# Routed experts computed by tiles of one expert group, through rows scattered to DRAM

## The diff under test

The chunk loop keeps the 4 shared chunks. For the routed part each normalized token row is written twice to a DRAM tensor (`expert_rows`), once for each of its two expert groups, by an indirect transfer; the row carries the four combine weights of that expert group and the row number of its result. Slots within an expert group are counted on TensorE with a triangular matrix of ones. Groups 0 to 11 and 12 to 15 form two parts with regions of their own; padding rows fill the last tile of each. A table of at most 99 and 35 tiles (134, always all computed) gives for each tile the first row and the column of the expert group's weights. A tile of 128 rows is then read, transposed, multiplied with the gate and up weights of the four experts of its group (256 hidden columns), weighed, transposed again, multiplied with the down weights, and its result rows are scattered to a second DRAM tensor (`expert_results`). At the end both result rows of each token are read back and added to the residual. The choice of four experts uses the eight-maximum and match-replace operations in place of pairwise comparisons. The loops over groups and tiles are unrolled.

```diff
+TILES = (2 * TOK * A_GROUPS // P + 3, 2 * TOK * (GROUPS - A_GROUPS) // P + 3)
+TILE0 = (0, TILES[0])
+TILE_MAX = max(TILES)
+ALL_TILES = sum(TILES)
...
+BASE = tuple(tuple(EG * sum(REGION[:a]) + g * REGION[a] for g in range(EG)) + (DUMMY_ROW + 3 * P * a,)
+             for a in range(2))
+XS = 8
+BACK_TILE = 106
+ADD_TILE = 105
+STEPS = 24
...
+    rows_d = nc.dram_tensor("expert_rows", (SLOTS, ROW), F32, kind="Internal").ap()
+    results_d = nc.dram_tensor("expert_results", (2 * TOKENS + PADS * P, D), F32, kind="Internal").ap()
+    results = results_d[0:2 * TOKENS, :].rearrange("(k t p) d -> p k t d", k=2, p=P)
...
+        def load(i, u):
+            k = u % XS
+            row = sp.value_load(table[0:1, 0, bass.ds(8 * i + u, 1)], min_val=0, max_val=SLOTS - P)
+            need(sp, result_in[u % 2], 16 * (4 * i + u // 2 - 3))
+            sp.dma_start(xs[:, k, :], rows_d[bass.ds(row, P), :]).then_inc(tile_in[k], 16)
+
...
+        def fetch(g):
+            b = back_buffer(g)
+            reused = [x for x in range(g) if back_buffer(x) == b]
+            if reused:
+                sp.wait_ge(back_added, 2 * reused[-1] + 2)
+            for k, rows_in in enumerate(back_rows(b)):
+                sp.dma_start(rows_in, results[:, k, GT * g:GT * g + GT, :]).then_inc(back_in[b], 16)
+
+        def store(g):
+            sp.wait_ge(back_added, 2 * g + 2)
+            sp.dma_start(out_rows[:, GT * g:GT * g + GT, :], h[:, GT * g:GT * g + GT, :]).then_inc(stored, 16)
...
+        sp.wait_ge(tabled, 1)
+        sp.wait_ge(dummies_in, 48)
+        sp.wait_ge(pads_in[0], 64)
+        for k in range(2):
+            sp.wait_ge(scattered[k], 2 * GT * 16 * A_GROUPS // 2)
+        for t in range(ALL_TILES):
+            if t == TILES[0]:
+                sp.wait_ge(tabled, 2)
+                sp.wait_ge(dummies_in, 96)
+                sp.wait_ge(pads_in[1], 64)
+                for k in range(2):
+                    sp.wait_ge(scattered[k], 2 * GT * 16 * GROUPS // 2)
+            load(t // 8, t % 8)
+            if t >= BACK_TILE and (t - BACK_TILE) % 2 == 0 and (t - BACK_TILE) // 2 < A_GROUPS:
+                g = (t - BACK_TILE) // 2
+                if g == 0:
+                    for k in range(2):
+                        sp.wait_ge(result_in[k], 16 * ((TILES[0] + 1 - k) // 2))
+                fetch(g)
+                if g >= 2:
+                    store(g - 2)
+        store(A_GROUPS - 2)
+        store(A_GROUPS - 1)
+        for k in range(2):
+            sp.wait_ge(result_in[k], 16 * (ALL_TILES // 2))
+        for g in range(A_GROUPS, GROUPS - 1):
+            fetch(g)
+        store(A_GROUPS)
+        fetch(GROUPS - 1)
+        for g in range(A_GROUPS + 1, GROUPS):
+            store(g)
         sp.wait_ge(stored, 16 * GROUPS)
 
...
+        def scatter(g, parity, t):
+            for k in range(2):
+                at = bass.IndirectOffsetOnAxis(ap=slot_int[:, parity, k, t:t + 1], axis=0)
+                nc.gpsimd.indirect_dma_start(out=rows_d, out_offset=at, in_=rows[:, parity, k, t, :],
+                                             in_offset=None).then_inc(scattered[parity], 16)
+
...
+        def scatter_result(i, u):
+            need_before(pool, consts_set, 1, (result_out, 8 * i + u + 1))
+            at = bass.IndirectOffsetOnAxis(ap=xs[:, u % XS, ROW_AT:ROW_AT + 1].bitcast(I32), axis=0)
+            nc.gpsimd.indirect_dma_start(out=results_d, out_offset=at, in_=silu[:, u % 2, D:2 * D],
+                                         in_offset=None).then_inc(result_in[u % 2], 16)
+
...
+        def body(g, m, parity):
+            static = isinstance(g, int)
+            if not static or g > 0:
+                label(g - 1, 1 - parity)
+                need_before(pool, consts_set, 1, (slots_ready, g), (labelled, g))
+                scatter(g - 1, 1 - parity, 0)
+                scatter(g - 1, 1 - parity, 1)
+            if not static or g < GROUPS - 1:
+                root(g + 1)
+            if not static or g > 0:
+                scatter(g - 1, 1 - parity, 2)
+                scatter(g - 1, 1 - parity, 3)
...
+        def number(g):
+            pe.wait_ge(marked, g + 1)
+            a = part(g)
+            nc.tensor.matmul(slot_ps, before[:], group_on[:], start=True, stop=False, skip_group_check=True)
+            for t in range(GT - 1):
+                nc.tensor.matmul(slot_ps[:, t + 1:, :], ones[:],
+                                 group_on[:, t, :].unsqueeze(1).to_broadcast([P, GT - 1 - t, EG]),
+                                 start=False, stop=False, skip_group_check=True)
+            mm = nc.tensor.matmul(slot_ps, ones[:], count[:, a, :].unsqueeze(1).to_broadcast([P, GT, EG]),
+                                  start=False, stop=True, skip_group_check=True)
+            mm.then_inc(slots_done, 1)
+
...
+        def body(g, m, parity):
+            static = isinstance(g, int)
+            following = not static or g < GROUPS - 1
+            for p in range(SHARED):
+                c = CH_ROUTED + p
+                if p == 3 and following:
+                    turn_x(g + 1, 1 - parity, 0)
+                need(pe, silu_done, SHARED * g + p - 1)
+                up_or_gate(g, parity, c, gate_w, gate_ps[p % 2], first=(p == 0)).then_inc(gate_done, 1)
+                if p == 0:
+                    logits(g, parity)
+                need(pe, hid_done, SHARED * g + p - 1)
                 up_or_gate(g, parity, c, up_w, up_ps[p % 2]).then_inc(up_done, 1)
-                if p == 0 and not first:
-                    turn_combine(g)
-                if p == SHARED and first:
-                    spread(g, c)
-                if routes and p in at["turned"]:
-                    turn_x(g + 1, at["turned"].index(p))
-                if routes and p == at["logits"]:
-                    logits(g + 1, 1 - parity)
-                if routes and p == at["scores"]:
-                    turn_scores(g + 1)
+                if p == 2:
+                    number(g)
+                if p == 3 and following:
+                    turn_x(g + 1, 1 - parity, 1)
                 if p > 0:
                     down(g, p - 1)
-                elif not first:
...
+                elif not static or g > 0:
+                    down(g - 1, SHARED - 1)
+                if p == 0:
+                    turn_scores(g)
+                if p == 1 and static and g == A_GROUPS:
+                    pe.wait_ge(score_out, g + 1)
+                    sum_up(0)
...
+        def turn_tile(i, u):
+            t = 8 * i + u
+            pe.wait_ge(tile_in[u % XS], 16 * (i + 1))
+            need(pe, tile_lo, t - 1)
+            for k in range(KC):
+                mm = nc.tensor.transpose(tile_ps[u % 2][:, k * P:(k + 1) * P],
+                                         xs[:, u % XS, k * P:(k + 1) * P], ident[:])
+            mm.then_inc(tile_turned, 1)
+
+        def expert_column(i, u):
+            return pe.value_load(table[0:1, 1, bass.ds(8 * i + u, 1)], min_val=0, max_val=3 * D)
+
+        def gate_and_up(i, u, column):
+            t = 8 * i + u
+            pe.wait_ge(tile_lo, t + 1)
+            need(pe, product_done, t - 1)
+            at = (u % 2) * P
+            for k in range(KC):
+                for n, (a, b) in enumerate(PASSES):
+                    mm = nc.tensor.matmul(gate_ps[u % 2][:].rearrange("p (w n) -> p w n", w=2),
+                                          xT[:, 0, a, k, at:at + P], both_w[b][:, :, k, bass.ds(column, D)],
+                                          start=(k == 0 and n == 0), stop=(k == KC - 1 and n == 2))
+            mm.then_inc(both_done, 1)
...
+        def turn_mid(i, u):
+            t = 8 * i + u
+            pe.wait_ge(weighted, t + 1)
+            need(pe, mid_lo, t - 1)
+            for c in range(2):
+                mm = nc.tensor.transpose(up_ps[u % 2][:, c * P:(c + 1) * P],
+                                         hid[:, u % 2, D + c * P:D + (c + 1) * P], ident[:])
+            mm.then_inc(mid_turned, 1)
+
+        def result(i, u, column):
+            t = 8 * i + u
+            pe.wait_ge(mid_lo, t + 1)
+            need(pe, result_out, t - 1)
+            mid = (hid_hi, hid_lo)
+            whole = (ffn_hi, ffn_lo)
+            for c in range(2):
+                for n, (a, b) in enumerate(PASSES):
+                    mm = nc.tensor.matmul(out_ps[u % 2][:, 0:D], mid[a][:, u % 2, c * P:(c + 1) * P],
+                                          whole[b][:, bass.ds(2 * column + (DOWN_AT + c * D), D)],
+                                          start=(c == 0 and n == 0), stop=(c == 1 and n == 2))
+            mm.then_inc(result_done, 1)
...
+        def tile(i, u):
+            t = 8 * i + u
+            static = isinstance(i, int)
+            if static and t == TILES[0]:
+                pe.wait_ge(tabled, 2)
+            gate_and_up(i, u, expert_column(i, u))
+            if static and t == 0:
+                sum_up(1)
+                pe.wait_ge(table_step, TABLE_STEPS + 1)
```

(243 more changed lines are left out.)

536 lines of the change are left out of this document (269 added, 267 removed).

## The program it belongs to

```python
scores = sigmoid(xf @ router_w.T)                      # 16 experts in 4 groups of 4
sb = scores + correction_bias
group_scores = top_k(sb.reshape(S, 4, 4), 2)[0].sum(-1)
group_mask = ...top_k(group_scores, 2)                 # 2 of the 4 groups
topk_idx = top_k(where(mask, sb, -inf), 4)[1]          # 4 experts, all in those 2 groups
w = scores[topk_idx]; w = w / (w.sum(-1) + 1e-20)
combine = zeros((S, 16)).at[..., topk_idx].add(w)
shared_out = (silu(xf @ shared_gate_w.T) * (xf @ shared_up_w.T)) @ shared_down_w.T   # 512 wide
h = silu(einsum('sc,ech->esh', xf, gate_w)) * einsum('sc,ech->esh', xf, up_w)        # 64 wide per expert
routed = einsum('esh,ehc->sc', h * combine.T[:, :, None], down_w)
out = resid + shared_out + routed                      # xf is the layer norm of resid
```

## The kernel as it stood

| | |
|---|---|
| time, median of 3 runs | 1629.67 us (1628.3 to 1631.53) |
| the profiled execution: time, span | 1628.35 us, 1626.6 us |
| PE busy | 1537.8 us, 95% |
| PEld (weight loads) busy | 1309.7 us, 81% |
| DVE busy | 1243.3 us, 76% |
| ACT busy | 895.3 us, 55% |
| POOL busy | 212.6 us, 13% |
| hardware queue | 14.63 MB, 2.9% of 16 engines' span |
| granted TensorE clock, mean | 0.989 of full speed |

### Profiler output for the unedited kernel

How to read it: one execution, slowest core, us unless ns; L and a number is a source line. 1 busy time by engine, 2 the same in 40 slices (tenths; PEclk the granted TensorE clock), 3 DMA queues, 4 the chain that set the end, 5 groups by cost and what they waited for, 6 DMA issues and landing times.

```text
span 1626.6 us, 38512 instructions
## 1 busy us (share of the span) xinstructions
PE 1537.8 (95%) x11936; PEld 1309.7 (81%) x11936; DVE 1243.3 (76%) x4564; ACT 895.3 (55%) x2948; POOL 212.6 (13%) x286
## 2 busy tenths in 40 slices
PE   3999999999999999959999999999999999999998
PEld 2788888888888888747888888888888888888887
DVE  3799999999999999957777667667766766776664
ACT  2888888888888888833333332332333233333322
POOL 3222222222222222000000000000000000000000
PEclk9899999999999999979999999999999999999999
DMA  1000000000000000000000000000000000000000
GB/s 50 21 22 21 21 21 21 21 21 21 21 21 20 18 21 21 8 7 1 14 14 1 14 13 8 6 13 13 0 13 13 13 0 13 13 1 13 13 14 13
DMA packets 19358, 24.20 MB, mean 15 GB/s; under 512 B 3360, under 2 KB 17088, under 8 KB 19168
## 3 DMA queue, kind: packets, MB, share of 16 engines
q1 hardware_dynamic: 14176, 14.63, 2.9%
q0 software_dynamic: 5120, 8.92, 2.2%
HBM read 15.15 MB, written 8.39 MB: 14 GB/s over the span
## 4 chain that ended last, share of the span: by engine, by line
PE 50%; issue 4%; DVE 2%; DVEq 0%; POOL 0%; ACT 0%; POOLq 0%
PE out_ps L907 16%; PE gate_ps L894 15%; PE up_ps L894 15%; PE combine_ps L888 2%; PE misc_ps L865 1%; PE misc_ps L857 1%; DVE hid_lo L1103 0%; PE misc_ps L872 0%; PE misc_ps L880 0%; DVE h L1111 0%; DVE hid L1096 0%; DVE stats L961 0%; ACT hid_hi L1203 0%; DVE scaled L1088 0%; DVE beats L1057 0%
## 5 line engine op out<-in xcount | busy, mean ns | idle before, releaser
L639 ACT ACTIVATE probs<-probs,neg_max 128x128 f32<-128x128 f32 x1024 | 396.4, 391 | 26.3 <-DVE recip L464 20.3
L1203 ACT ACTIVATE hid_hi<-hid 128x512 fp32r<-128x512 f32 x192 | 121.3, 632 | 336.3 <-DVE hid L1096 336.3
L1198 ACT ACTIVATE silu<-gate_ps 128x512 f32<-128x512 f32 x192 | 114.7, 597 | 236.1 <-PE gate_ps L894 235.9
L894 PE MATMUL gate_ps<-xT,ffn_hi 128*128 128x512 f32 x768 | 242.0, 396 | 0.0
L894 PE MATMUL up_ps<-xT,ffn_hi 128*128 128x512 f32 x768 | 241.8, 396 | 0.0
L456 DVE CUSTOM_DVE_ANT_0 probs<-scores_ps,mask 128x128 f32<-128x128 f32 x1024 | 227.8, 281 | 10.0 <-issue 9.8
L907 PE MATMUL out_ps<-ffn_hi,hid_hi 128*128 128x256 f32 x768 | 221.3, 288 | 6.1 <-DVE h L1111 4.8
L907 PE MATMUL out_ps<-ffn_lo,hid_hi 128*128 128x256 f32 x768 | 214.8, 280 | 0.0
L907 PE MATMUL out_ps<-ffn_hi,hid_lo 128*128 128x256 f32 x768 | 214.7, 280 | 0.0
L639 ACT ACTIVATION_READ_ACCUMULATOR probs<-probs,neg_max 128x1 f32 x1024 | 194.5, 190 | 0.0
L1103 DVE TENSOR_TENSOR hid_lo<-hid,hid_hi 128x512 fp32r<-128x512 f32 x192 | 132.7, 691 | 60.4 <-ACT hid_hi L1203 50.1
(11 more groups left out here) (126 smaller groups left out, 2645.4 us busy)
## 6 DMA issues: line engine op xcount, KB each, us to landing
out<-h SPq DMA_DIRECT2D x16, 512.0 KB, 2.9
piece<-in_ffn_w SPq DMA_DIRECT2D x32, 144.0 KB
probs<-in_attn_w SPq DMA_DIRECT2D x1, 1024.0 KB, 5.3
emb_rows<-in_emb,idx_pair POOLq DMA_INDIRECT x64, 2.8
a_rows<-in_lora_a,idx_pair POOLq DMA_INDIRECT x64, 2.4
router_raw<-in_router SPq DMA_DIRECT2D x1, 128.0 KB, 2.0
expert_sel_raw<-in_sel SPq DMA_DIRECT2D x1, 128.0 KB, 2.3
ident<-in_ident SPq DMA_DIRECT2D x1, 64.0 KB, 2.2
```

Source lines behind the costliest of these rows:

```text
L639: last = nc.scalar.activation(probs[:, j, :], probs[:, j, :], ACT.Exp, bias=neg_max[:, j:j + 1], scale=-1.0, accum_out=sums[:, j:j + 1])
L894: mm = nc.tensor.matmul(ps[:], w[a][:, k, c * P:(c + 1) * P], xT[:, parity, b, k, :], start=(k == 0 and n == 0), stop=(k == KC - 1 and n = ...
L1198: nc.scalar.activation(silu[:, p % 2, :], gate_ps[p % 2][:], ACT.Silu).then_inc(silu_done, 1)
L1203: nc.scalar.activation(hid_hi[:, p % 2, :], hid[:, p % 2, :], ACT.Copy).then_inc(hid_hi_done, 1)
```

## Measured

Run time went up by 1.1%.

The changed kernel takes 1649.99 us (median of 4 runs, 1646.85 to 1650.91) against 1630.6 us of the kernel before: 1.0109 times as long, 95% interval 1.0094 to 1.0123. It is 1.1% slower. TensorE has less to do and is less busy, 1418.6 us (86% of the span) in place of 1537.8 (95%).

The account below looks back on a forecast made before the run. TensorE was taken to set the pace in the expert half: 1629.7 - 566 (routed chunks) + 409 (tiles) + 72 (group losses) + 28 (last read-back) + 12 (start and hand-over) = 1585 us, range 1490 to 1680.

Parts of the forecast that it names:

- the 25.8 forecast: Shared part of each of 16 groups: 21.3 us of work left after the routed chunks go, plus 4.5 us lost.
- the term for what each group loses: Shared part of each group: fitting all its routing there loses 4.5 us per group, 72 us in all.
- the lump: The 4.5 us lost per group, taken for VectorE's routing work and ScalarE's eight normalizing passes together.
- the eight scatters fit on GpSimd: Shared part of a group: eight scatters of normalized rows at 1.3 us each fit on GpSimd.
- VectorE, at 21 to 25 us: Shared part of a group: VectorE's routing comes to 21 to 25 us against about 20 us of TensorE work.
- The prediction's own way to the slow side: Register loads and operands stall TensorE: tile 3.6 us, group 26, kernel about 1675 us; chance of slower overall 0.26.
- the 3.05 forecast: Each of 134 tiles: 2.55 us of TensorE work plus 0.5 us for registers, 409 us in all.
- where 0.5 had been allowed: Each tile: an estimated 0.5 us for two register loads and twelve register-addressed operands on TensorE.
- A second rival: From the follow-ups, shared groups: VectorE sets the length, group above 28 us, kernel above 1610 us; no chance given.
- The routed chunks: Expert half: removing 8 chunks of 4.42 us in each of 16 groups saves 566 us, all on the path.
- The unshared tail: End of kernel: nothing covers the return of the last four groups, 20 us of transfers, 28 with waits.
- Start and hand-over: Start of the kernel and hand-over between stages: 12 us added.

## Afterwards

### Why the prediction was wrong

The prediction was 1585 us, 2.7% faster, and the kernel became 1.1% slower, 1650 us, inside the stated range of 1490 to 1680 us but on the other side of no change.

**The main cause.** The groups are held up by a ring through the two buffers of the normalized rows; a third buffer with earlier passes brought 89 us back. The shared part of a group takes 30.7 us, not the 25.8 forecast (21.3 of remaining work and 4.5 lost). 16 times that difference is 78 us, more than the whole 65 us by which the sum was off. The step that failed is the term for what each group loses once its routing has to fit beside four chunks: forecast at 4.5 us, 72 us in all, it measured 9.4 us, 150 in all. That step saw that ScalarE's eight normalizing passes stand ahead of the next transposes, but put them inside the lump and did not ask what they wait for. And "the eight scatters fit on GpSimd" was a statement about GpSimd's busy time alone. They fit, but they hold the buffer: the rows of group g+1 can be written only when the last scatter of group g-1 has landed. So there is a ring with one turn per group, 31.0 us in the trace: eight scatters on GpSimd, the last issued 10.6 us after the first, about 2.4 us until it has landed, 4.1 us of normalizing on ScalarE, 6.1 us for the transposes and the fourth chunk on TensorE, 6.9 us on VectorE to the last routing step, behind which the next eight scatters stand, and 0.8 us until they start. From 740 to 1206 us TensorE waits 70.0 us in 14 waits for those rows, and behind such a wait it runs about 6 us at half clock: the transposes, gate and up there take 5.8 us in place of 3.2.

**It is shown by what removed it.** A third row buffer together with passes that start one chunk earlier gave 1561.0 us, 89 us less than the changed kernel and 4.4% faster than the kernel before; the wait fell from 70.0 to 1.4 us, and a group to 25.6 us. That is close to the 25.8 us the prediction gave a group, but for other reasons, and so in part by luck: the prediction had VectorE, at 21 to 25 us, as what stretches a group, and VectorE was busy 16.8 us a group. What that kernel loses is, by an estimate from its trace from 718.3 to 1127.8 us, 2.4 us a group of waits of TensorE (38 us in all, 22.6 of them for the group choice) and 1.8 us of clock (0.93 granted), of which the prediction has no word. The third buffer alone gave 38 us, the earlier passes alone nothing that can be measured (1.0099 against 1.0109 of the time before, within the interval), and releasing the transposes after four of the eight passes 40 us. Filling the wait with useless products gave 23 us, 20 of them within the groups: that part of the loss is the clock, not the wait.

The Trainium skill, "TensorE: Matmul & The Clock Gate", What's actually happening, says that the throttled state is the default and that activity releases it. The trace of the changed kernel agrees: a granted clock of 0.51 from 952 to 958 us behind the idle stretch and 1.00 from 958 to 978 us. With the wait filled, the mean from 760 to 1110 us rose from 0.86 to 0.94.

**The rival.** The prediction's own way to the slow side was a tile of 3.6 us with a group of 26 us, which it put at about 1675 us, from register loads and register-addressed operands on TensorE. (With the 21.3 us of a group's remaining work, its own sum gives 1661.) That is not what happened: 71 tiles were issued 2.82 us apart, less than the 3.05 forecast. Register loads and register-addressed operands cost about 0.27 us a tile over the 2.55 us of products and transposes, where 0.5 had been allowed. A second rival, VectorE as the limit of a group, would have left 28 us or more per group with the ring removed; measured was 25.6.

**What held.** The routed chunks left the path with their 566 us, as far as an estimate can tell: without the ring TensorE was busy 367.6 us in 16 groups, and with about 27 us of that put down to the half clock, 21.3 us a group are left, as priced. A tile was 0.23 us cheaper than forecast (378 us for 134 against 409). The tiles still took 415 us: 25 of them were lost where results were read back beside them, which the prediction had priced only for the last four groups. With all read-back moved behind the tiles these ran 25 us faster and the kernel 34 us slower. The unshared tail was 25 us against 28. Start and hand-over, priced at 12 us, cost nothing before the first gate product (716.5 against 719.7 us); a hand-over of about 12 us appears inside the 415.

The Trainium skill, "DMA: Bandwidth & Descriptors", Issuing engines are not separate DMA queues, says that transfers issued by different engines run on the same 16 DMA engines and interleave. The trace agrees: GpSimd's scatters landed in 6.1 us (median from 1508 to 1590 us) beside SyncE's read-back and in 2.4 us in the same stretch without it.

What stays open: what the remaining 4.3 us of a group over the 21.3 would give back. None of the waits left with three buffers and earlier passes was removed by itself. Nor was the ring cut at another place, by putting VectorE's last routing steps ahead of the fourth chunk's product: in the changed kernel VectorE idles 4.7 and 3.5 us (949.5 to 958.5 us) right before that product, and the slot counts that the steps read were finished on TensorE at about 946 us.

### What to carry to other kernels

When a stage is shortened, write down the ring through each of its buffers, from the last reader back to the next writer, with landing times, and compare its length with the new stage. Here a leg of 17 us (scatters, landing, normalizing) was harmless work by busy time and, with the 14 us that follow it on TensorE and VectorE, set the pace of a group with 21 us of TensorE work. And price a wait of TensorE of several microseconds with the half clock behind it, here about 6 us behind a wait of 4.7.

### What the runs showed of the hardware that I had not expected

- Register-addressed operands are cheap on TensorE. In the changed kernel's gate products the sequencer's register operations take tens of ns, and six products with their load took about 1.65 us in the chain against 1.40 with fixed addresses in the kernel before; no run separates the load from the addressing (columns: count, then min, median and max in ns):

```profile
L1185 PEldq FUSED_REGOPS  x268: 37/46/51, 1207.7 to 1616.2; - x134
L1185 PEldq ALU_OP  x268: 32/32/36, 1207.9 to 1616.3; - x134
```

- Useless products can pay: 540 of them, about 5.8 us in each of 15 groups, made the kernel 23 us faster, since the transposes, gate and up behind them ran at full clock (3.2 us in place of 5.8).
- The clock fell behind a short wait too: with three buffers and earlier passes TensorE idled 1.4 us from about 906.8 us, and the granted clock was 0.50 from 910 to 913 us while it was busy throughout.
- An indirect scatter of 128 rows keeps GpSimd 0.96 us, and the landing of a result scatter had a median of 2.4 us without the read-back and 6.1 us beside reads and stores that brought the DMA share to 0.81 (both from 1508 to 1590 us).
